# One block instead of two: a mixture of experts and the shared network behind it

### What does this kernel compute?

```python
x = x + _layernorm(attention(_layernorm(x), ...))        # x: 16 x 512 x 128, float32
x = x + _layernorm(_L0_ffn_ref(_layernorm(x), ...))

def _L0_ffn_ref(x, router_w, rg, ru, rd, sg, su, sd):    # 8 experts, 2 per row, capacity 1280
    ...
    xg = xf[dispatch]                                     # rows of each expert
    gate = silu(einsum('ech,ehi->eci', xg, rg))           # rg, ru: 128 x 512 per expert
    up = einsum('ech,ehi->eci', xg, ru)
    eout = einsum('eci,eih->ech', gate * up, rd)
    routed = zeros_like(xf).at[dispatch.reshape(-1)].add(weighted(eout).reshape(-1, h))
    shared = silu(x @ sg) * (x @ su) @ sd                 # sg, su: 128 x 1024
    return shared + routed
```

### Which lines change?

The third block is gone: its work now stands behind the experts' work in the second block, on each engine. The shared units use the experts' tiles for gate, hidden, high and low halves, and the same PSUM banks. While PE begins shared units 0, 1 and 2 it does the last three down products of the experts; the experts' last copies and transposes stand between the first shared units as well, and so do the last scatters on GpSimd, four ahead of its first low half (unit 3), and two behind it. The mix of kept batch 0 moves from step 0 to step 1 of the shared work (a step is one batch). The tile `gated` is doubled, so SiLU waits for the hidden product one unit further back. The split weights of the experts and their transposed rows now lie in the columns of `xf_hi` and `xf_lo` that held the kept batches.

```diff
-            w_hi = [sb2(f"w_hi{q}", [P, 3 * W], F32R) for q in range(2)]
-            w_lo = [sb2(f"w_lo{q}", [P, 3 * W], F32R) for q in range(2)]
+
+
+            KEPT_X = B // 2 * N
+            assert 2 * 3 * W + 2 * N <= KEPT_X
+            w_hi, w_lo = ([t[:, q * 3 * W:(q + 1) * 3 * W] for q in range(2)] for t in (xf_hi, xf_lo))
+            xt_hi, xt_lo = ([t[:, KEPT_X - (q + 1) * N:KEPT_X - q * N] for q in range(2)] for t in (xf_hi, xf_lo))
...
-            gated = sb2("gated", [P, N])
+            gated = [sb2(f"gated{q}", [P, N]) for q in range(2)]
...
+            sy_ps, sr_ps = bank[4], bank[6]
...
+            POOLS = (3, 5, 7)
+
+            def need_shared_low(eng, g, c):
+
+                by_pool = sum(x <= c for x in POOLS) if c >= 0 else sum(x <= CS + c for x in POOLS) - len(POOLS)
+                if c % CS in POOLS:
+                    need(eng, Q["t_hlo_g"], g * len(POOLS) + by_pool)
+                else:
+                    need(eng, Q["t_hlo_v"], g * (CS - len(POOLS)) + c + 1 - by_pool)
...
+                for q in range(2):
+                    sp.wait_ge(y_out[q], scattered_before(E // 2, q))
+                load_routed(KEPT, 0)
+                load_routed(FRESH, 0)
...
-                    if warm or c >= 1:
-                        act.wait_ge(R["r_hid"], unit(m, c))
+                    if warm or c >= 2:
+                        act.wait_ge(R["r_hid"], unit(m, c) - 1)
                     n = size(c // CR)
-                    nc.scalar.activation(gated[:, 0:n], gate_ps[c % 2][:, 0:n], ACT.Silu).then_inc(R["r_silu"], 1)
+                    nc.scalar.activation(gated[c % 2][:, 0:n], gate_ps[c % 2][:, 0:n], ACT.Silu).then_inc(R["r_silu"], 1)
...
-                high(M - 1, 2 * UPE - 1, True)
-                y_copy(M - 1, PAIR - 1, True)
...
+                def shared_silu(g, c):
+                    act.wait_ge(Q["t_gate"], g * CS + c + 1)
+                    if isinstance(g, int) and g == 0 and c < 2:
+                        act.wait_ge(R["r_hid"], UNITS - 1 + c)
+                    need(act, Q["t_hid"], g * CS + c - 1)
+                    nc.scalar.activation(gated[c % 2][:, :], gate_ps[c % 2][:, :], ACT.Silu).then_inc(Q["t_silu"], 1)
+
+                def shared_high(g, c):
+                    act.wait_ge(Q["t_hid"], g * CS + c + 1)
+                    if isinstance(g, int) and g == 0 and c < RING:
+                        act.wait_ge(R["r_down"], UNITS - RING + 1 + c)
+                    need(act, Q["t_down"], g * CS + c - RING + 1)
+                    copy(h_hi[c % RING][:, :], hid[c % 2][:, :]).then_inc(Q["t_hhi"], 1)
...
+                def step(g, first, second):
+                    for c in range(CS):
+                        shared_silu(g, c)
+                        if c >= 1:
+                            shared_high(g, c - 1)
+                        elif not first:
+                            shared_high(g - 1, CS - 1)
+                        else:
+                            high(M - 1, 2 * UPE - 1, True)
+                        if c == CR - 1 and first:
+                            y_copy(M - 1, PAIR - 1, True)
+                        if c == LAG - 1 and not first:
+                            shared_y(g - 1)
+                        if c == (3 if second else 1) and not first:
+                            squares_of(KEPT, g - 1)
...
+                def shared_low(b, c):
+                    g.wait_ge(Q["t_hhi"], b * CS + c + 1)
+                    if isinstance(b, int) and b == 0 and c < RING:
+                        g.wait_ge(R["r_down"], UNITS - RING + 1 + c)
+                    need(g, Q["t_down"], b * CS + c - RING + 1)
+                    g.tensor_tensor(h_lo[c % RING][:, :], hid[c % 2][:, :], h_hi[c % RING][:, :].bitcast(F32),
+                                    ALU.subtract).then_inc(Q["t_hlo_g"], 1)
+
+
+                scatter(g, E // 2 - 1, PAIR - 2, range(size(PAIR - 2) // P))
+                shared_low(0, 3)
+                scatter(g, E // 2 - 1, PAIR - 1, range(size(PAIR - 1) // P))
+                shared_low(0, 5)
+                shared_low(0, 7)
+                shared_low(1, 3)
+                powers(1)
+                shared_low(1, 5)
+                shared_low(1, 7)
+                assert POOLS == (3, 5, 7)
+                with g.Fori(2, HB) as b:
+                    powers(b)
+                    for c in POOLS:
+                        shared_low(b, c)
+                powers(HB)
+                powers(HB + 1, slice(FRESH * J, FRESH * J + J))
...
-                y_copy(M - 1, PAIR - 2, True)
-                y_copy(M - 1, PAIR - 1, True)
...
+                def shared_hidden(g, c):
+                    v.wait_ge(Q["t_silu"], g * CS + c + 1)
+                    v.wait_ge(Q["t_up"], g * CS + c + 1)
+                    if isinstance(g, int) and g == 0 and c < 2:
+                        need_low(v, M - 1, 2 * UPE - 2 + c)
+                    else:
+                        need_shared_low(v, g, c - 2)
+                    v.tensor_tensor(hid[c % 2][:, :], gated[c % 2][:, :], up_ps[c % 2][:, :],
...
+                def step(g, first, second):
+                    for c in range(CS):
+                        shared_hidden(g, c)
+                        if c >= 1 and c - 1 not in POOLS:
+                            shared_low(g, c - 1)
+                        if first:
+
+                            if c == 2:
+                                y_copy(M - 1, PAIR - 2, True)
+                            if c == 5:
+                                y_copy(M - 1, PAIR - 1, True)
+                            continue
+
+                        if second and c == 1:
+                            mix_first(KEPT, 0)
+                        if second and c == 2:
+                            mix_second(KEPT, 0)
+                        if second and c == 4:
+                            variance(KEPT, 0).then_inc(Q["t_ve"], 1)
+                        if not second and c == 1:
+                            variance(KEPT, g - 1)
+                            variance(FRESH, g - 2).then_inc(Q["t_ve"], 1)
+                        if c == 3:
+                            if not second:
+                                final(FRESH, g - 2, g)
+                            mix_first(FRESH, g - 1)
+                        if c == 4:
+                            mix_second(FRESH, g - 1)
+                        if c == 5:
+                            final(KEPT, g - 1, g)
+                        if c == CS - 2:
+                            mix_first(KEPT, g)
+                        if c == CS - 1:
+                            mix_second(KEPT, g)
...
-                for c in range(2 * UPE - LAG, 2 * UPE):
-                    down(M - 1, c, True)
-                y_in_rows(M - 1, PAIR - 2, True)
-                y_in_rows(M - 1, PAIR - 1, True)
-
-
-
-
-        with ExitStack() as c3:
...
+                def shared_gate_up(g, c):
                     b = batch[FRESH](g)
+                    opening = isinstance(g, int) and g == 0 and c < 2
+                    if opening:
+                        pe.wait_ge(R["r_silu"], UNITS - 1 + c)
+                        pe.wait_ge(R["r_hid"], UNITS - 1 + c)
                     need(pe, Q["t_silu"], g * CS + c - 1)
                     a = (xf_hi[:, ds(b * N, N)], xf_lo[:, ds(b * N, N)])
-                    product(gate_ps[c % 2][:, :], c * P, *a, True, True).then_inc(Q["t_gate"], 1)
+                    shared_product(gate_ps[c % 2][:, :], c * P, *a, True, True).then_inc(Q["t_gate"], 1)
                     need(pe, Q["t_hid"], g * CS + c - 1)
-                    product(up_ps[c % 2][:, :], IS + c * P, *a, True, True).then_inc(Q["t_up"], 1)
-
-                def down(g, c):
-                    need_low(pe, g, c)
+                    shared_product(up_ps[c % 2][:, :], IS + c * P, *a, True, True).then_inc(Q["t_up"], 1)
...
                 def step(g, first):
                     for c in range(CS):
-                        gate_up(g, c)
+                        shared_gate_up(g, c)
                         if c >= LAG:
-                            down(g, c - LAG)
+                            shared_down(g, c - LAG)
                         elif not first:
-                            down(g - 1, CS + c - LAG)
+                            shared_down(g - 1, CS + c - LAG)
+                        else:
+                            down(M - 1, 2 * UPE - LAG + c, True)
+                        if first and c == 1:
+                            y_in_rows(M - 1, PAIR - 2, True)
+                        if first and c == CR:
+                            y_in_rows(M - 1, PAIR - 1, True)
                         if c == LAG and not first:
-                            y_in_rows(g - 1)
+                            shared_rows(g - 1)
 
                 step(0, True)
                 step(1, False)
                 with pe.Fori(2, HB) as g:
                     step(g, False)
```

(276 more changed lines are left out.)

12 lines of the change are left out of this document (7 added, 5 removed).

### Where does the old version spend its time?

How to read it: one execution, slowest core, us unless ns; L and a number is a source line. 1 busy time by engine, 2 the same in 40 slices (tenths; PEclk the granted TensorE clock), 3 DMA queues, 4 the chain that set the end, 5 groups by cost and what they waited for, 6 DMA issues and landing times. The chain is left out here.

```text
span 738.8 us, 13588 instructions
## 1 busy us (share of the span) xinstructions
PE 650.0 (88%) x3284; PEld 493.3 (67%) x3284; DVE 579.8 (78%) x1920; ACT 453.6 (61%) x1111; POOL 433.0 (59%) x389
## 2 busy tenths in 40 slices
PE   4668999999999899997739999999999599999992
PEld 2445666676666566665528888888887488777771
DVE  5658998889888899877718777787875278999995
ACT  2646676776777676764417666666665266666662
POOL 3524778777777777787721676676766433333332
PEclk9779999999999999999959999999999799999997
DMA  7701222122221500000021333213310022222231
GB/s 237 286 15 49 68 73 73 72 72 68 67 69 42 188 7 7 8 9 5 4 80 30 102 101 106 87 63 105 96 50 28 29 90 79 92 85 85 89 106 61
DMA packets 29865, 55.12 MB, mean 75 GB/s; under 512 B 6370, under 2 KB 13522, under 8 KB 29826
## 3 DMA queue, kind: packets, MB, share of 16 engines
q1 hardware_dynamic: 23170, 44.11, 18.4%
q0 software_dynamic: 6656, 10.57, 4.1%
HBM read 26.16 MB, written 31.78 MB: 78 GB/s over the span
## 5 line engine op out<-in xcount | busy, mean ns | idle before, releaser
L368 POOL DMA_INDIRECT slot_x<-a_wide,a_slot_now x128 | 134.3, 1049 | 61.4 <-issue 36.6
L1129 POOL DMA_INDIRECT routed_y<-y_rows,dest x80 | 90.9, 1136 | 27.0 <-issue 25.9
L1240 ACT ACTIVATE gated<-bank 128x512 f32<-128x512 f32 (+1 forms) x96 | 50.6, 527 | 66.3 <-PE bank L1423 49.8
L356 POOL TENSOR_TENSOR a_rs<-a_ve,mhalf 128x4 f32<-128x4 f32 (+1 forms) x52 | 67.1, 1291 | 38.2 <-DVE a_ve L774 22.3
L1338 DVE TENSOR_TENSOR hid<-gated,bank 128x512 f32<-128x512 f32 (+1 forms) x96 | 57.2, 595 | 38.4 <-PE bank L1423 32.4
L1631 POOL TENSOR_TENSOR t_h_lo<-t_hid,t_h_hi 128x512 fp32r<-128x512 f32 x24 | 33.7, 1403 | 67.9 <-ACT t_h_hi L1575 67.9
L1421 PE MATMUL bank<-xt_hi,w_lo 128*128 128x512 f32 (+1 forms) x192 | 71.5, 372 | 1.4 <-DVE xt_lo L1329 1.4
L1580 ACT ACTIVATE t_gated<-bank 128x512 f32<-128x512 f32 x64 | 38.0, 593 | 53.6 <-PE bank L1746 52.4
L1301 POOL TENSOR_TENSOR h_lo<-hid,h_hi 128x512 fp32r<-128x512 f32 (+1 forms) x32 | 32.7, 1020 | 64.7 <-ACT h_hi L1247 64.3
L1422 PE MATMUL bank<-xt_lo,w_hi 128*128 128x512 f32 (+1 forms) x192 | 69.4, 361 | 0.0
L1423 PE MATMUL bank<-xt_hi,w_hi 128*128 128x512 f32 (+1 forms) x192 | 69.4, 361 | 0.0
(11 more groups left out here) (212 smaller groups left out, 1958.1 us busy)
## 6 DMA issues: line engine op xcount, KB each, us to landing
routed_y<-shared SPq DMA_DIRECT2D x16, 512.0 KB
routed<-routed_y SPq DMA_DIRECT2D x16, 512.0 KB, 3.5
slot_x<-a_wide SPq DMA_DIRECT2D x10, 524.0 KB, 6.6
xg<-slot_x SPq DMA_DIRECT2D x16, 262.0 KB, 2.7
res<-x SPq DMA_DIRECT2D x16, 256.0 KB, 3.0
out<-fin SPq DMA_DIRECT2D x16, 256.0 KB, 2.0
slot_x<-a_wide,a_slot_now POOLq DMA_INDIRECT x128
raw<-rg SPq DMA_DIRECT2D x8, 256.0 KB, 3.0
```

Source lines behind the costliest of these rows:

```text
L356: g.tensor_tensor(dst[:, 0:width], src[:, 0:width], mhalf[:, 0:width], ALU.pow).then_inc(S[done], 1)
L368: g.indirect_dma_start(out=slot_x, out_offset=bass.IndirectOffsetOnAxis(ap=slot_now[q][:, c:c + 1], axis=0), in_=row_of(xf[q], c % J), in_ ...
L1129: g.indirect_dma_start(out=routed_y, out_offset=bass.IndirectOffsetOnAxis(ap=dest[k][:, j:j + 1], axis=0), in_=y_rows[k % 2][:, j * H:(j + ...
```

### How long did it take before?

| | |
|---|---|
| median of the timed runs | 738.36 us |
| the profiled execution's own time | 740.87 us |
| its span in the trace | 738.8 us |
| TensorE (PE) busy | 650.0 us, 88% |
| VectorE (DVE) busy | 579.8 us, 78% |
| ScalarE (ACT) busy | 453.6 us, 61% |
| GpSimd (POOL) busy | 433.0 us, 59% |
| mean granted TensorE clock | 0.959 |

### What did the forecast say?

The prediction took PE to set the pace in both stages, so only the seam counted: 738.4 - 12.1 (seam) + 1.5 (GpSimd's order) = 727.8 us, range 723.5 to 733.

### Faster or slower?

New time over old: 0.9922, so faster.

The changed kernel takes 732.0 us (728.48 to 733.59, 8 runs), the kernel before 737.73 us on the same chip (735.11 to 739.2, 8 runs). The ratio is 0.9922, 95% interval 0.9899 to 0.9945: 5.7 us less, between 4.1 and 7.5. The forecast was 727.8.

What follows compares the result with a forecast made beforehand.

Steps and rivals of the forecast that it cites:

- Nothing inside the stages from the doubled tile and the moved weights: Expert and shared stages: PE busy 40.00 of 40 and 123.03 of 124 us, so these changes should bring nothing there.
- The seam, 9.0 us of idling, 0.9 us ahead of the transposes, 2.2 us of half clock: Between expert and shared stages: PE's idling, an earlier loss and half clock all go, 12.1 us on the path.
- Some 1.5 us back from GpSimd's order: Shared units' start: four scatters delay GpSimd's first low half to near 584 us; PE wants it at about 582.4.
- One mix more on VectorE, absorbed by slack: Step 1 of the shared work: one more mix for DVE, busy 109.74 of 124 us; slack should about absorb it.
- The routed rows, loaded earlier: Routed rows are loaded earlier than before; the claim was that they come just in time, with no cost in the sum.
- changing the blocks takes 4.6 us: At the seam, after DVE's last copy waits until 577.09 us for a scatter: the block change takes some 4.6 us more.

### Why was the prediction right about the seam, and wrong about the end?

The cause of the measured 5.7 us: in one block PE goes from the experts' units straight into the shared ones, so that a seam with 9.0 us of idling and a half-clock start is gone; by the traces that is worth 9.0 to 10.1 us between the last gate or up product of the experts and the last shared product (157.15 us before, 147.03 to 148.12 in four executions after). Of it 3.0 us come back at the end of the program, where GpSimd's drain now stands last.

- *Nothing inside the stages from the doubled tile and the moved weights: right for the tile, open for the weights.* PE is busy for all of the expert stage. With SiLU's old wait put back the stage took 184.04 us, the changed kernel 184.70, and its 1.5 us more at half clock make up that difference. The kernel before took 185.76 us, some 0.6 us more than its half clock explains. No run moved the weights alone, so the source of these 0.6 us stays open.
- *The seam, 9.0 us of idling, 0.9 us ahead of the transposes, 2.2 us of half clock: right, and on the path.* The granted clock over 11 us at the start of the shared stage was 0.74 before, after 9 us without a matmul, and is 1.00 after. The 0.74 is a mean of both levels: 0.50 (1.2 GHz) from PE's restart to 586.6 us, 1.00 (2.4 GHz) from 586.9 us on. The Trainium skill ("TensorE: Matmul & The Clock Gate", section "What's actually happening") says that the clock is set by how busy PE has been recently, with 1.2 GHz the idle level; the trace agrees, 0.74 behind the idle seam against 1.00 without it. The forecast left out two more waits of PE at the old seam, 0.2 and 0.56 us ahead of the experts' last down products, which went as well.
- *Some 1.5 us back from GpSimd's order: the mechanism was right, the size not.* PE's gaps in the shared stage grew from 2.2 to 4.8 us. The forecast had one wait, for the low half behind four scatters (0.95 us). It missed the second, 1.73 us: the late low half held up a hidden product on VectorE, this the copy of the last rows behind it, this the last two scatters by 2.63 us, and these the next low half on GpSimd. With the first low half put ahead of three of the scatters the waits for GpSimd fell from 3.1 to 1.6 us, and the kernel took 730.35 us against 732.0, a difference within the noise of the timed runs.
- *One mix more on VectorE, absorbed by slack: right.* No wait of PE for that mix is among its waits in the shared stage. The routed rows, loaded earlier, came in time too: no wait for them is among VectorE's.
- *The step that failed: that changing the blocks takes 4.6 us, which then simply goes.* It isn't the blocks that take this time. GpSimd's drain ran for 9.33 us, 4.3 us longer than any other engine needed. It did not simply go: in the changed kernel the scatters and the program's end share a block, and there a drain of 7.66 us ends 3 us after SyncE, which waits for the last store, is done. The sum had no term for that. With a drain added in a gap of GpSimd, 6.62 us were spent there, 0.08 us were left at the end, the stretch from the last shared product to the end of the program fell from 16.26 to 13.24 us, and the kernel took 729.55 us. In the old kernel, with GpSimd drained four times on the way, PE idled 4.7 us at the seam instead of 9.0, and the time fell from 738.13 to 735.83.

The sum with measured terms: 10.6 us were forecast (12.1 from the seam less 1.5); with 0.8 for the two waits left out, less 1.2 for the larger waits, less 3.0 at the end, it is 7.2 us. The two traces show 7.1, and 6.0 with the slowest execution after; the timed runs 5.7, with an interval of 4.1 to 7.5. That 732.0 us lies in the forecast's range of 723.5 to 733 is owed to the width of the range. With the early drain and the first low half ahead, both together, the kernel took 727.33 us, where the forecast had 727.8; that they come so close is partly luck, since runs of one kernel here spread over some 5 us.

The hint stood in the trace of the kernel before: the profile named PE's own queue as the releaser at the seam, but the view of the block's last line lists all drains, and GpSimd's is the one that ends at 581.84. The Trainium skill ("Perfetto Trace Analysis", section "Sequencer-only Instruction (DRAIN, etc)") says that such a record starts when its semaphores are satisfied and ends when its execution is complete. The trace is in line with that: GpSimd's record of 9.33 us ended 4.3 us after the last other engine's drain, so it is not a wait for them.

### What carries over to other kernels?

When two stages are joined, list for each engine what it did at the border, drains included, and ask where each piece goes: work that the border hid or paid can turn up at the next one, here the program's end. The scatters of results that GpSimd issued left a bill at its next drain here; a drain put into a gap of 7.12 us paid it without holding anybody up, while drains put where GpSimd had no such gap cost some 1.3 us in the expert stage of the old kernel. And an engine in order that gets a few long pieces ahead of a short one on the path (four scatters, then a low half) delays more than that one piece, since the engines that wait for it hold up what feeds the next.

### What did the runs show of the hardware that was not expected?

GpSimd's drain takes time for scatters that have long landed. From the end of GpSimd's last instruction it was 0.08 us with no scatter since the drain before, 0.57 us with 6 and 6.62 us with 80, the same to the hundredth in all six drains behind 80: (6.62 - 0.08) / 80 = 0.08 us per scatter. For the 74 of the old expert block that gives 6.1 us, and 6.11 were measured. In the kernel before with drains added in the expert block, that block's drains don't lie on this line: from the end of the last scatter they took 1.40 us with 2, 1.79 with 12 and 2.13 with 20, where it gives 0.2, 1.1 and 1.7. There the last scatter had only just been issued and landed 0.9 us later; what makes up the rest is not shown. Waiting for the scatters' semaphores on GpSimd beforehand doesn't change the 6.62 us. But the first block, with 128 scatters into the expert slots, ends with a drain of only 1.40 us by this measure, in every kernel here; why it doesn't owe the same per scatter stays open, and so does what the drain does in this time.
